# Six local-attention layers: from a hardware loop to one straight program

**Profiler page.** The page is one execution under the profiler, slowest core; times in us unless marked ns, Lnnn a source line. Parts: engine busy times, 40 slices in busy tenths (PEclk is TensorE's granted clock), DMA queues, the critical chain, the costliest instruction groups (busy, mean ns, idle before and its releaser), DMA issues. The chain is left out here.

```text
span 6031.6 us, 133507 instructions
## 1 busy us (share of the span) xinstructions
PE 5122.0 (85%) x49616; PEld 2615.2 (43%) x49616; DVE 3317.8 (55%) x6356; ACT 3776.5 (63%) x10667; POOL 2134.9 (35%) x1789
## 2 busy tenths in 40 slices
PE   7997999899998999899989999899973189889972
PEld 3223444444443444344444444344431045545562
DVE  4333666466655665566646665566656734434432
ACT  3786788578866877587857787588730045445520
POOL 0112454144424543244414443354400144343304
PEclk8998999999999999999999999899985589988996
DMA  0002333133313333133313332233300100000045
GB/s 21 1 1 89 105 114 123 36 111 108 111 54 99 113 101 99 59 111 108 112 42 108 109 108 79 77 113 108 113 4 1 34 1 2 2 3 1 1 133 48
DMA packets 265398, 416.30 MB, mean 69 GB/s; under 512 B 43602, under 2 KB 87657, under 8 KB 262784
## 3 DMA queue, kind: packets, MB, share of 16 engines
q1 hardware_dynamic: 259920, 399.82, 21.7%
q0 software_dynamic: 4784, 7.45, 1.4%
HBM read 53.12 MB, written 11.53 MB: 11 GB/s over the span
## 5 line engine op out<-in xcount | busy, mean ns | idle before, releaser
L963 ACT ACTIVATE pr<-banks,nm,rnl 128x96 f32<-128x96 f32 x3072 | 1276.0, 442 | 9.7 <-DVE nm L712 3.2
L838 POOL TENSOR_TENSOR pr<-pr,ri 128x768 f32<-128x768 f32 x384 | 564.2, 1469 | 1691.0 <-DVE ri L719 1677.1
L1031 PE MATMUL banks<-xs,wqkv 128*128 128x512 f32 x1536 | 877.9, 668 | 118.6 <-POOL xs L832 78.8
L707 DVE TENSOR_REDUCE banks<-banks 128x8 f32<-128x768 f32 x384 | 371.2, 967 | 662.3 <-PE banks L1098 661.6
L963 ACT ACTIVATION_READ_ACCUMULATOR pr<-banks,nm,rnl 128x1 f32 x3072 | 663.4, 216 | 0.0
L662 DVE TENSOR_TENSOR t<-banks,rot 128x512 f32<-128x512 f32 x768 | 520.2, 677 | 145.1 <-ACT sqs L934 145.0
L848 POOL TENSOR_TENSOR xq<-xcsd,t 128x512 f32<-128x512 f32 x384 | 489.5, 1275 | 156.4 <-DMA t<-t 155.6
L1130 PEld LDWEIGHTS banks<-pt,vb 96*64 96x64 f32 x12288 | 397.2, 140 | 304.4 <-DVE pt L725 201.3
L666 DVE TENSOR_TENSOR xcsd<-banks,rot 128x512 f32<-128x512 f32 x768 | 520.4, 678 | 0.0
L947 ACT ACTIVATE vst<-banks 128x512 f32<-128x512 f32 x384 | 229.3, 597 | 458.9 <-PE banks L1041 449.2
L1283 POOL TENSOR_TENSOR pr<-pr,ri 128x256 f32<-128x256 f32 (+3 forms) x256 | 320.2, 1253 | 515.9 <-DVE ri L1319 515.8
(11 more groups left out here) (306 smaller groups left out, 8554.5 us busy)
## 6 DMA issues: line engine op xcount, KB each, us to landing
t<-t SPq DMA_DIRECT2D x1536, 128.0 KB, 2.1
vb<-vst SPq DMA_DIRECT2D x192, 384.0 KB, 4.3
vb<-vst SPq DMA_DIRECT2D x192, 256.0 KB, 3.6
vb<-vst SPq DMA_DIRECT2D x96, 128.0 KB, 4.8
wqkv<-p_Wqkv SPq DMA_DIRECT2D x7, 1536.0 KB, 8.3
wup<-p_wup SPq DMA_DIRECT2D x16, 512.0 KB, 4.5
rot<-c_rot SPq DMA_DIRECT2D x7, 1024.0 KB, 7.5
vb<-vst SPq DMA_DIRECT2D x96, 64.0 KB, 3.8
```

The costliest lines, as they stand in the source:

```text
L707: dve.tensor_reduce(maxima.rearrange("p (l a) -> p l a", a=2), scored.rearrange("p a (l k) -> p l a k", k=KB), AX.X, ALU.max, negate=True)\
L838: pool.tensor_tensor(probs, probs, m.ri[:, i % 2, :].unsqueeze(2).to_broadcast([P, 2 * PH, KB]), ALU.mult).then_inc(s["norm"], 1)
L963: last = act.activation(m.pr[:, i % 2, pl, a, :], s_ps[:, a, pl * KB:(pl + 1) * KB], ACT.Exp, bias=m.nm[:, i % 2, 2 * pl + a:2 * pl + a + ...
L1031: pe.matmul(ring(g, n), m.wqkv[:, col:col + P], m.xs[:, g // 2 % 2, :], start=True, stop=True)\
```

**Timings so far.**

| what | value |
|---|---|
| median of 3 runs | 6035.57 us |
| profiled execution: time, span | 6033.39 us, 6031.6 us |
| instructions executed | 133507 |
| TensorE matmul busy | 5122.0 us (85%) |
| VectorE busy | 3317.8 us (55%) |
| ScalarE busy | 3776.5 us (63%) |
| GpSimd busy | 2134.9 us (35%) |
| mean granted TensorE clock | 0.913 |
| first operation on the rotary tables of a layer, issue of their reload, six times | 512.5 us; 1046.6 to 4349.2 us |

**Reference program.**

```python
for i in range(DEPTH):                       # 6
    x = attn_layer(shift_tokens(x), Wqkv[i], q_scale[i], k_scale[i], Wo[i]) + x
    x = ffn_layer(shift_tokens(x), ln_g[i], ln_b[i], W1[i], b1[i], W2[i], b2[i]) + x

def attn_layer(x, Wqkv, qs, ksc, Wo):
    q, k, v = heads(x @ Wqkv)                # 16 heads of 64
    q, k = l2norm(q) * qs, l2norm(k) * ksc
    q = q * cos * scale + rotate_half(q) * sin * scale
    k = k * cos / scale + rotate_half(k) * sin / scale
    return local_attention(q, k, v) @ Wo     # softmax over own and previous window

def ffn_layer(x, g, bln, W1, b1, W2, b2):
    a, gate = split((layernorm(x) * g + bln) @ W1 + b1)
    return a * gelu(gate) @ W2 + b2
```

**Patch.** The loop goes; one stage holds all six layers as straight code. `steps()` yields a layer number too. Half-sequences, items and sequences are counted through (`NH * layer + ...`, `NI * layer + ...`, `B * layer + ...`), buffer indices take them modulo their ring, and every wait compares with a count that runs on over the layers. Where two layers meet, waits are put in for buffers and PSUM banks that the tail used. The scaling of the tables and the loads for the next layer move from behind the steps into step `j == 6`, and are left out in the last layer.

```diff
-def local_layer(nc, m, d, layer):
+def local_layers(nc, m, d):
...
         def steps():
-            for i in range(-KT, FIRST + TAIL):
-                h, t = divmod(i, KT)
-                yield i, h, t, (h + 1 if h + 1 < NH else None), i - FIRST
+            for layer in range(DEPTH):
+                for i in range(-KT, FIRST + TAIL):
+                    h, t = divmod(i, KT)
+                    yield layer, i, h, t, (h + 1 if h + 1 < NH else None), i - FIRST
...
+        def free_at(layer, n):
+            name, count = uses[n][1:]
+            return name, per_layer[name] * layer + count
...
         def _(dve):
             def rotary(g, n):
                 u, z = NU * g + n, n % 2
+                if g and g % NH == 0 and n == 0:
+                    dve.wait_ge(s["rot"], g // NH)
+                    dve.wait_ge(s["w2"], NK * B * (g // NH))
+                    dve.wait_ge(s["fsq"], B * (g // NH))
+                    dve.wait_ge(s["ln"], B * (g // NH))
                 dve.wait_ge(s["sq"], u + 1)
...
-            dve.wait_ge(s["next"], 16 * 4)
-            rotary_tables(dve, m).then_inc(s["rot"], 1)
+                if j == 6 and layer + 1 < DEPTH:
+                    dve.wait_ge(s["next"], 16 * 4 * (layer + 1))
+                    rotary_tables(dve, m).then_inc(s["rot"], 1)
...
         def _(pool):
...
+                if r >= B:
+                    pool.wait_ge(s["fout"], r - B + 1)
+                here = r % B * T
-                pool.tensor_copy(m.xs[0:half, r % 2, :], m.xn[0:half, r * T:(r + 1) * T]).then_inc(s["xs"], 1)
+                pool.tensor_copy(m.xs[0:half, r % 2, :], m.xn[0:half, here:here + T]).then_inc(s["xs"], 1)
...
-            shifted(0)
-            for i, h, t, g, j in steps():
+            for layer, i, h, t, made, j in steps():
+                g = None if made is None else NH * layer + made
+                if i == -KT:
+                    shifted(B * layer)
...
         def _(sp):
...
+                if i == 0:
+                    if layer:
+                        sp.wait_ge(s["fout"], B * layer)
+                    sp.dma_start(m.lnp, d["p_lnp"][layer, :, :]).then_inc(s["w"], 16)
+                    sp.dma_start(m.b1, d["p_b1"][layer, :, :]).then_inc(s["w"], 16)
...
+                if j == 6 and layer + 1 < DEPTH:
+                    nexts = attention_loads(m, d, layer + 1)
+                    sp.wait_ge(s["t1"], NU * NH * (layer + 1))
+                    sp.dma_start(m.rot, d["c_rot"]).then_inc(s["next"], 16)
...
         def _(pe):
             def proj(g, n):
...
+                if n == 0 and g and g % NH == 0:
+                    pe.wait_ge(s["next"], 16 * 4 * (g // NH))
                 if n >= 3:
                     pe.wait_ge(s["t1"], u - 2)
+                elif g and g % NH == 0:
+                    name, count = free_at(g // NH - 1, n - 3)
+                    pe.wait_ge(s[name], count)
                 elif g:
                     pe.wait_ge(s["unit"], PH * (g - 1) + n + 2)
...
-            proj(0, 0)
-            proj(0, 1)
-            for i, h, t, g, j in steps():
+            for layer, i, h, t, half_made, j in steps():
...
+                if i == -KT:
+                    proj(half0, 0)
+                    proj(half0, 1)
...
-                    with nc.Fori(0, DEPTH) as layer:
-                        local_layer(nc, m, d, layer)
+                    local_layers(nc, m, d)
```

More of the change, by code:

```diff
@@ L593, in ring @@
         def ring(g, use):
-            return a_ps[((NU + 4 + PH) * g + use) % 3]
+            return a_ps[(ROUND * (g // NH) + (NU + 4 + PH) * (g % NH) + use) % 3]
         def swap(n):
@@ L627, in local_layer, with local @@
         place_of = {use[0]: n for n, use in enumerate(uses)}
-        def bank(*use):
-            return a_ps[((NU + 4 + PH) * NH + place_of[use]) % 3]
+        per_layer = {"fout": B, "scaled": B, "out": NH, "xc": B, "ge": NK * B, "hid": NK * B, "fsd": B}
+        ROUND = (NU + 4 + PH) * NH + len(uses)
+        def local(use):
+            size = NH if use[0] == "wo" else B
+            return use[1] // size, (use[0], use[1] % size) + use[2:]
+        def bank(*use):
+            layer, name = local(use)
+            return a_ps[(ROUND * layer + (NU + 4 + PH) * NH + place_of[name]) % 3]
+        def free_at(layer, n):
+            name, count = uses[n][1:]
+            return name, per_layer[name] * layer + count
         def freed(*use):
-            return uses[place_of[use] - 3][1:] if place_of[use] >= 3 else ("unit", PH * NH)
+            layer, name = local(use)
+            if place_of[name] < 3:
+                return "unit", PH * NH * (layer + 1)
+            return free_at(layer, place_of[name] - 3)
         def out_bank(h):
-            return ring(h + 2, NU + 1) if h + 2 < NH else bank("wo", h)
+            return ring(h + 2, NU + 1) if h % NH + 2 < NH else bank("wo", h)
         fx = (m.t3[:, 2, :], m.xcsd[:, 3, :])
@@ L727, in add @@
             def add(h):
-                here = slice(h // 2 * T, (h // 2 + 1) * T)
+                here = slice(h % NH // 2 * T, (h % NH // 2 + 1) * T)
                 dve.wait_ge(s["wo"], h + 1)
@@ L733, in centered @@
                 dve.wait_ge(s["mean"], c + 1)
-                if c == 0:
-                    dve.wait_ge(s["sum"], NU * NH)
+                if c % B == 0:
+                    dve.wait_ge(s["sum"], NU * NH * (c // B + 1))
                 if c >= 3:
@@ L742, in diagonal @@
                 dve.wait_ge(s["fsd"], c + 1)
-                dve.reciprocal(m.rsn[:, c, :], m.sdn[:, c, :]).then_inc(s["rs"], 1)
+                dve.reciprocal(m.rsn[:, c % B, :], m.sdn[:, c % B, :]).then_inc(s["rs"], 1)
                 dve.wait_ge(s["rs"], c + 1)
@@ L748, in diagonal @@
                                   m.ident.unsqueeze(1).to_broadcast([P, KT, P]),
-                                  m.rsn[:, c, :].unsqueeze(2).to_broadcast([P, KT, P]), ALU.mult).then_inc(s["diag"], 1)
+                                  m.rsn[:, c % B, :].unsqueeze(2).to_broadcast([P, KT, P]), ALU.mult).then_inc(s["diag"], 1)
             def normed(c):
                 dve.wait_ge(s["rsb"], c + 1)
-                if c == 0:
-                    dve.wait_ge(s["w"], 16 * 4)
+                if c % B == 0:
+                    dve.wait_ge(s["w"], 16 * 4 * (c // B + 1))
                 if c >= 4:
@@ L772, in rows_out @@
             def rows_out(c):
-                here = slice(c * T, (c + 1) * T)
+                here = slice(c % B * T, (c % B + 1) * T)
                 dve.wait_ge(s["w2"], NK * (c + 1))
@@ L776, in rows_out @@
                                          in1=m.xn[:, here], op0=ALU.add, op1=ALU.add).then_inc(s["fout"], 1)
-            for i, h, t, g, j in steps():
+            for layer, i, h, t, made, j in steps():
+                g = None if made is None else NH * layer + made
+                item0, seq0 = NI * layer, B * layer
                 units = UNITS[t] if g is not None else ()
@@ L781, in _ @@
                 if item(i):
-                    negmax(i)
+                    negmax(item0 + i)
                 if 1 <= j <= B:
-                    diagonal(j - 1)
+                    diagonal(seq0 + j - 1)
                 if item(i - 1):
-                    probs_t(i - 1)
+                    probs_t(item0 + i - 1)
                 if j >= 2:
-                    rows_out(j - 2)
+                    rows_out(seq0 + j - 2)
                 if 1 <= j <= B:
-                    normed(j - 1)
+                    normed(seq0 + j - 1)
                 if j in WO_AT:
-                    add(WO_AT[j])
+                    add(NH * layer + WO_AT[j])
                 if 0 <= j < B:
-                    centered(j)
+                    centered(seq0 + j)
                 if units:
@@ L803, in _ @@
                 if t == KT - 1 and h >= 1 and j < 0:
-                    add(h - 1)
+                    add(NH * layer + h - 1)
                 if t == KT - 1 and g is not None:
@@ L808, in _ @@
                 if item(i):
-                    row_sums(i)
+                    row_sums(item0 + i)
                 for n in units[early:]:
@@ L815, in _ @@
                 for k in range(NK if 1 <= j <= B else 0):
-                    hidden(j - 1, k)
-            dve.wait_ge(s["next"], 16 * 4)
-            rotary_tables(dve, m).then_inc(s["rot"], 1)
+                    hidden(seq0 + j - 1, k)
+                if j == 6 and layer + 1 < DEPTH:
+                    dve.wait_ge(s["next"], 16 * 4 * (layer + 1))
+                    rotary_tables(dve, m).then_inc(s["rot"], 1)
         @block.gpsimd
@@ L829, in shifted @@
                     pool.wait_ge(s["sum"], NU)
-                pool.tensor_copy(m.xs[0:half, r % 2, :], m.xn[0:half, r * T:(r + 1) * T]).then_inc(s["xs"], 1)
+                if r >= B:
+                    pool.wait_ge(s["fout"], r - B + 1)
+                here = r % B * T
+                pool.tensor_copy(m.xs[0:half, r % 2, :], m.xn[0:half, here:here + T]).then_inc(s["xs"], 1)
```

(127 more changed lines are left out.)

**Predicted.** The prediction took idle TensorE at the five seams between layers as the loss to remove, with layers still in order on TensorE: 6035.6 - 63 (seams) + 2.5 (scaling in the tail) - 2 (last layer) = 5973 us, range 5955 to 5990.

**After the run.** The edit saved 1.3% of the run time.

The kernel with the change took 5965.35 us (median of 4 runs, 5937.23 to 5973.02) against 6035.4 us for the kernel before (4 runs, 6031.96 to 6041.53). The ratio is 0.9874, 95% interval 0.9841 to 0.9907, so 56 to 96 us faster. The prediction was 5973 us, range 5955 to 5990. The five seams between layers account for 65 us of it.

What follows compares the result with a forecast made beforehand.

Steps and rivals of the forecast that it cites:

- The seam: Between two layers: last down projection to first rotary product shrinks from 14.7 to about 2.0 us, saving 63 us for five.
- GpSimd's wait before each copy: Before the shifted-token copy at a seam: GpSimd waits 49.8 us, so its operands could have been ready long before.
- The scaling inside the tail: Rotary table scaling on VectorE, 1.66 us for four operations, moves into each layer's tail; charged 0.5 us a seam.
- The last layer: At the end of the sixth layer: the table scaling is dropped, saving about 2 us.
- Starved engines: In the straight-code layers: engines lack instructions, stalls of some 16 us a layer, about 6065 us; chance of slower 0.03.
- Instruction traffic: Instruction transfers over the kernel, 6.68 + 2.34 MB: the loop already reloads its body each pass, so straight code moves the same.

**Why the prediction was right, and which term was off.**

**The main cause** is the closed hole between two layers. From the start of the tail's last addition to the first rotary product of the next layer there were 14.73 us in the kernel before and 1.69 us after, mean of five seams: 5 x 13.04 = 65.2 us of the 70 us by which the medians differ. Three parts are shown by taking them away one after the other. Straight code with the barriers kept took 6012.85 us, against 6038.82 us for the kernel before on the same chip, and has seams of 11.18 us, so the hardware loop costs 3.55 us each. The trace of the kernel before shows where they go: at its first seam GpSimd's copy comes 3.39 us behind the loop's branch, with nothing but transfers of instructions between. With the barriers gone too, but the table scaling and the first token copy left until the tail is done, the kernel took 5969.74 us and seams are 4.57 us, so barrier and semaphore clearing cost 6.61. In the traces with barriers GpSimd spends 4.0 to 4.3 us of a seam clearing 57 semaphores one after another; no run takes that out alone. Doing scaling and copy ahead, inside the tail, brings 1.69, another 2.88; the times cannot show this last part, as the runs of the two kernels overlap (5954.04 to 5992.04 us with the work done late, 5937.23 to 5985.73 us with it done ahead). Sum: 3.55 + 6.61 + 2.88 = 13.04.

**The seam.** The prediction took 14.7 us off the timeline, from the end of the last down projection, 0.04 us before the addition starts. It expected 2.0 to remain, and so 12.7 us a seam, 63 us for five (5 x 12.7 is 63.5). Measured were 13.04 and 65.2 us. The 49.8 us that it gave for GpSimd's wait before each copy are the longest of five waits, whose mean is 49.6; nothing in the sum hangs on it. Part of the gain is TensorE's granted clock, which the prediction did not name: behind the hole the first projections run at 0.50, the lower level of 1.2 GHz; without the hole at 1.00, 2.4 GHz. The windows of these projections, of before and then of after, show it (columns: stretch, length, busy us and count of PE, PEld, DVE, ACT and POOL, granted clock, DMA share, GB/s):

```profile
1168.60:1171.40 2.80, 2.77 (x4) 1.22 (x5) 0.03 (x1) 0.75 (x2) 0.00 (x0) 0.50 0.07 7
```

```profile
1170.90:1173.00 2.10, 2.10 (x6) 0.94 (x5) 0.91 (x2) 0.73 (x2) 0.00 (x0) 1.00 0.00 0
```

From TensorE's first projection to the first rotary product it took 1171.37 - 1168.63 = 2.74 us before and 1172.84 - 1170.95 = 1.89 us after. The Trainium skill (TensorE: Matmul & The Clock Gate, section What's actually happening) has an idle array fall to half rate and activity release it; the trace agrees, 0.50 behind 11.99 us without a matmul.

**The scaling inside the tail.** It was charged 0.5 us a seam and costs 0.08: from the fifth to the eighth addition of the tail are 1156.68 - 1124.23 = 32.45 us before and 1171.15 - 1138.62 = 32.53 us after. This is the one term that was clearly mis-sized, 2.5 us in all where 0.4 was due; VectorE had the slack.

**The last layer.** Leaving out its scaling was put at 2 us; from the last addition to VectorE's first operation in the code behind the layers the time fell from 7.40 to 5.64 us, 1.76 us.

**The sum.** By these terms, 6035.4 - 65.2 + 0.4 - 1.8 = 5968.8 us, between the 5973 us that were predicted and the 5965.35 us that were measured; the changed kernel timed a second time took 5972.8 us against 6038.82. That the sum comes this close is partly luck. In the two profiles of the changed kernel the layers without seams were 12.7 and 19.3 us longer than in the kernel before, and the unchanged code behind them 19.4 and 10.5 us shorter; in the first profile, with 3.8 us more ahead of the layers, these nearly cancel. What is shown is the seam, the same to 0.01 us in both.

**Starved engines.** The prediction's way to a slower kernel, 16 us of stalls a layer in straight code (which on 5973 us gives 6069 for six layers, where it said about 6065), did not come. Six layers without their seams took 3867.74 us in the loop and 3869.58 us as straight code with barriers, and TensorE was idle for 286.4 and 285.3 us of them; in the two profiles of the changed kernel it was idle for 288.6 and 287.6 us. Instruction traffic fell from 9.02 to 8.48 MB. The prediction had expected the same amount: that the loop loads its body in every pass was right, but the transfers behind each branch come on top.

**What stays open.** The layers without seams took 3880 and 3887 us in two profiles of the changed kernel, 13 and 19 us more than in the kernel before, but 3855 us in the one without barriers whose copy and scaling are late. TensorE's idle time in them is the same within 3.3 us, so the difference is not a wait for instructions: its busy time for the same matmuls was 3581 us in the kernel before, 3592 and 3599 us in the changed one and 3567 us in the one with late work. Layer by layer the length goes with the granted clock, from 634.0 us at 0.98 to 650.7 us at 0.96. One or two profiles of each, with granted clocks of 0.96 and 0.97 over the layers, do not tell whether work without a pause costs some clock.

**What to carry to other kernels.**

Where a loop body ends in a barrier, read the seam from the timeline as the time from the last useful operation to the first dependent one of the next pass, and multiply it by the number of seams; here that forecast 63 us, and five seams gave 65.2. Three things shorten such a seam: dropping the loop, dropping the barrier with its clearing, and moving what is independent into the work ahead. They were worth 3.55, 6.61 and 2.88 us of a seam here, taken out in this order; no other order was run. See also what fills the hole: here the longest single piece was the clearing of 57 semaphores, 4.3 us. Whether fewer semaphores would have made the barrier cheap was not tried. When the expected gain is near the spread from execution to execution, judge a variant by the durations of its seam, not by the span.

**What the runs showed of the hardware.**

The same changed kernel took from 5937.23 to 5985.73 us, and the time goes with the mean granted clock of TensorE: 0.923 at the fastest, 0.913 at the slowest of these runs. With equal busy times of the other three engines the attention of the second block was 781 us long at 0.93 and 807 us at 0.88. Over all runs of both, one execution of each kernel could have put the change anywhere from some 31 to 122 us (6016.72 - 5985.73 and 6059.16 - 5937.23).

On TensorE's queue the loop's branch took 3.57 to 4.33 us in each of the five passes that went back, and 79 ns where the loop ended.

A VectorE scaling and a GpSimd copy, independent of each other, slowed each other when they met in the seam: with copy and scaling late, the four scalings took 2.37 us where they take 1.66 alone, two of them 828 to 835 ns where the median is 480, and the copies 0.70 and 0.69 us where they take 0.61. The Trainium skill (SBUF — State Buffer, section Who interferes with whom) names a port pair that VectorE in some modes shares with GpSimd, the second comer waiting; the trace agrees in that both got longer in all five seams, though no run here tells the port from another cause.
